# The mask of a local attention: added by VectorE in the score banks instead of by two bfloat16 products on TensorE

## The diff under test

The two products that wrote the mask are left out, and the score products start their part of the banks themselves. A product of one column is put ahead of them. VectorE, in `centre`, adds the mask (now float32, spread over heads) to both banks in place, and waits for that before it takes the maxima.

```diff
-        mask32 = sb("mask32", [P, TT, HD])
-        mask = sb("mask", [P, TT, HD], BF16)
+        mask = sb("mask", [P, TT, HD])
...
-                for odd in range(2):
-                    nc.tensor.matmul(score[:, odd, :], identb[:, :], mask[:, t:t + 1, :].to_broadcast([P, PAIRS, HD]),
-                                     start=True, stop=False, skip_group_check=True)
+                nc.tensor.matmul(score[:, 0, 0:1], identb[:, :], identb[:, 0:1], start=True, stop=True)
                 for pair in range(PAIRS):
...
                             last = nc.tensor.matmul(score[w * WIN:(w + 1) * WIN, odd, pair * HD:(pair + 1) * HD],
                                                     qT[r, t, pair, w * WIN:(w + 1) * WIN], keys,
-                                                    start=False, stop=True, skip_group_check=True)
+                                                    start=True, stop=True)
...
                 dve.wait_ge(scored.sem, scored.at(tau, 1))
                 s = score.rearrange("p b (a e) -> p b a e", e=HD)
+                open_keys = mask[:, t:t + 1, :].unsqueeze(1).to_broadcast([P, 2, PAIRS, HD])
+                nc.vector.tensor_tensor(s, s, open_keys, ALU.add).then_inc(masked.sem, 1)
+                dve.wait_ge(masked.sem, masked.at(tau, 1))
                 nc.vector.tensor_reduce(mx[:, t, :, :], s, AX.X, ALU.max).then_inc(maxed.sem, 1)
```

More of the change, by code:

```diff
@@ L850, in transformer_stage @@
         v_done, v_kept, pv_done = ev("v_done"), ev("v_kept"), ev("pv_done", 2)
-        scored, maxed, centred, exped, den_sum, den_inv, prob_ready, o_copied, out_done, z_added = (
-            ev(n) for n in "scored maxed centred exped den_sum den_inv prob_ready o_copied out_done z_added".split())
+        scored, masked, maxed, centred, exped, den_sum, den_inv, prob_ready, o_copied, out_done, z_added = (
+            ev(n) for n in "scored masked maxed centred exped den_sum den_inv prob_ready o_copied out_done z_added".split())
         ln_stats, ln_moments, ln_logged, ln_rstd, xn_centred, xn_ready = (
@@ L862, in _ @@
             sp.dma_start(base[:, :, :, :], d["rope"]).then_inc(consts, 16)
-            sp.dma_start(mask32[:, :, :], d["local_mask"]).then_inc(consts, 16)
+            sp.dma_start(mask[:, :, :], d["local_mask"]).then_inc(consts, 16)
             for l in range(DEPTH):
@@ L1244, in _ @@
             pe.wait_ge(zeroed, 5)
-            pe.wait_ge(masks_ready, 5)
+            pe.wait_ge(masks_ready, 4)
             turn_input(0, 0)
@@ L1360, in _ @@
         def _(dve):
-            for e in (roped, summed, clamped, maxed, centred, den_sum, den_inv, z_added, ln_stats, ln_moments,
+            for e in (roped, summed, clamped, masked, maxed, centred, den_sum, den_inv, z_added, ln_stats, ln_moments,
                       gated, y_added):
@@ L1364, in _ @@
             dve.wait_ge(consts, 32)
-            nc.vector.tensor_copy(mask[:, :, :], mask32[:, :, :]).then_inc(masks_ready, 1)
             nc.vector.tensor_copy(identb[:, :], k.ident[:, :]).then_inc(masks_ready, 1)
```

## What the kernel has to compute

```python
def local_attention(q, k, v):                      # windows of w = 32
    ...
    bk2, bv2 = (look(bk), look(bv))                # the window before and this one: 64 keys
    mask = (it < jb) | (it > jb + w) | (jb == -1)
    sim = jnp.einsum('bhwie,bhwje->bhwij', bq, bk2) * QK_SCALE
    sim = jnp.where(mask, -jnp.finfo(sim.dtype).max, sim)
    attn = jax.nn.softmax(sim, -1)
    out = jnp.einsum('bhwij,bhwje->bhwie', attn, bv2)
```

## The kernel as it stood

| | |
|---|---|
| time, median of 3 | 4871.99 us (4866.45 to 4878.07) |
| the profiled execution's own time | 4863.11 us |
| its span | 4861.4 us |
| TensorE busy (products) | 4421.3 us, 91% |
| VectorE busy | 3153.7 us, 65% |
| ScalarE busy | 2729.3 us, 56% |
| GpSimd busy | 2625.0 us, 54% |
| 1000 to 2000 us: TensorE, VectorE, ScalarE, GpSimd busy | 969.57, 690.30, 606.23, 619.30 us |
| 1000 to 2000 us: granted TensorE clock | 0.99 |

### Profiler output for the unedited kernel

How to read it: one execution, slowest core, us unless ns; L and a number is a source line. 1 busy time by engine, 2 the same in 40 slices (tenths; PEclk the granted TensorE clock), 3 DMA queues, 4 the chain that set the end, 5 groups by cost and what they waited for, 6 DMA issues and landing times. The chain is left out here.

```text
span 4861.4 us, 165534 instructions
## 1 busy us (share of the span) xinstructions
PE 4421.3 (91%) x72708; PEld 2877.1 (59%) x72708; DVE 3153.7 (65%) x4106; ACT 2729.3 (56%) x3932; POOL 2625.0 (54%) x1465
## 2 busy tenths in 40 slices
PE   7489999999999999999999999999957999788868
PEld 5256666666666666666666666666634554344435
DVE  3477776767667676677666666667633333699964
ACT  4256665666566666656656665656632343577733
POOL 0266666666566665666656665666622111577742
PEclk8699999999999999999999999999987898899989
DMA  2100001000100001100010001100010000211100
GB/s 54 51 11 18 17 20 37 25 15 20 28 26 22 20 17 32 27 20 18 22 33 23 19 17 33 28 18 16 19 38 12 5 4 1 93 79 77 70 16 16
DMA packets 186590, 136.07 MB, mean 28 GB/s; under 512 B 122410, under 2 KB 172595, under 8 KB 183795
## 3 DMA queue, kind: packets, MB, share of 16 engines
q1 hardware_dynamic: 185843, 125.10, 8.6%
HBM read 68.51 MB, written 4.03 MB: 15 GB/s over the span
## 5 line engine op out<-in xcount | busy, mean ns | idle before, releaser
L1005 POOL TENSOR_TENSOR tf_qk<-tf_qk,tf_rot 128x1024 f32<-128x1024 f32 x384 | 908.7, 2366 | 1214.4 <-DVE tf_rot L1388 1214.4
L1071 PE MATMUL tf_psum<-tf_Wqkv,tf_xsT 128*128 128x512 f32 x1536 | 747.7, 610 | 66.2 <-issue 44.6
L1012 POOL TENSOR_TENSOR tf_qk<-tf_qk,tf_rn 128x1024 f32<-128x1024 f32 x384 | 724.2, 1912 | 55.3 <-ACT tf_rn L1271 55.3
L1264 ACT ACTIVATE tf_sq<-tf_psum 128x1024 f32<-128x1024 f32 x384 | 393.4, 1024 | 530.7 <-DVE tf_rot L1388 530.7
L1384 DVE TENSOR_TENSOR tf_qk<-tf_psum,tf_table 128x1024 f32<-128x1024 f32 x384 | 467.4, 1217 | 263.2 <-PE tf_psum L1071 262.6
L1144 PE MATMUL tf_psum<-tf_probT,tf_V 32*64 32x64 f32 (+1 forms) x27648 | 493.5, 219 | 7.2 <-issue 6.6
L1071 PEld LDWEIGHTS tf_psum<-tf_Wqkv,tf_xsT 128*128 128x128 f32 x1536 | 274.0, 194 | 349.0 <-issue 338.6
L1394 DVE TENSOR_REDUCE tf_ss<-tf_sq 128x16 f32<-128x1024 f32 x384 | 457.5, 1191 | 21.8 <-ACT tf_sq L1264 21.8
L1144 PEld LDWEIGHTS tf_psum<-tf_probT,tf_V 32*64 32x64 f32 x27648 | 442.8, 133 | 45.8 <-issue 41.0
L1388 DVE TENSOR_TENSOR tf_rot<-tf_psum,tf_table 128x1024 f32<-128x1024 f32 x384 | 465.8, 1213 | 0.0
L1053 PE MATMUL tf_psum<-ident,tf_qk 128*128 128x128 f32 x3072 | 409.5, 276 | 3.4 <-ACT tf_qT L1283 2.4
(11 more groups left out here) (313 smaller groups left out, 7542.0 us busy)
## 6 DMA issues: line engine op xcount, KB each, us to landing
mb_Csb<-mb_kept SPq DMA_DIRECT2D x16, 2048.0 KB, 7.1
tf_zr<-z SPq DMA_DIRECT2D x96, 128.0 KB, 2.7
z<-tf_z SPq DMA_DIRECT2D x48, 256.0 KB, 2.5
tf_Wqkv<-in_Wqkv_split SPq DMA_DIRECT2D x18, 512.0 KB, 3.7
tf_zu<-z SPq DMA_DIRECT2D x97, 64.0 KB
tf_zu<-z SPq DMA_DIRECT2D x97, 63.5 KB
tf_zsh<-tf_z SPq DMA_DIRECT2D x96, 64.0 KB
tf_zsh<-tf_z SPq DMA_DIRECT2D x96, 63.5 KB
```

What stands on the lines that cost most here:

```text
L1005: nc.gpsimd.tensor_tensor(v, v, rot[:, kind, :], ALU.add).then_inc(added.sem, 1)
L1012: nc.gpsimd.tensor_tensor(v, v, rn[:, t, HEADS * kind:HEADS * (kind + 1)].unsqueeze(2) .to_broadcast([P, HEADS, HD]), ALU.mult).then_inc(n ...
L1071: last = nc.tensor.matmul(proj[:, half, :], xsT[:, step.unit(0), WIN + t * P:WIN + (t + 1) * P], Wqkv[:, c:c + 512], start=True, stop=True)
L1264: nc.scalar.activation(sq[:, kind, :], flat2(proj), ACT.Square).then_inc(squared.sem, 1)
```

## Timing with the edit

The kernel now needs 0.93% more time.

| | before | after |
|---|---|---|
| time, median | 4872.96 us (4866.45 to 4878.07, 4 runs) | 4917.47 us (4914.87 to 4921.30, 4 runs) |
| ratio | | 1.0093, 95% interval 1.0075 to 1.0110 |
| the profiled execution's own time | 4863.11 us | 4914.87 us |
| its span | 4861.4 us | 4913.1 us |
| transformer stage (first q projection to the last start on its PSUM tile) | 3394.0 us | 3440.9 us |

What follows compares the result with a forecast made beforehand. The prediction took TensorE to set the transformer's pace, except where another engine must answer first. Step changes of -0.42, -0.1, 0 and +1.6 us gave about +1.1 us a group, +53 us over 48 groups: 4922 us, range 4855 to 4960.

Steps and rivals of the forecast that it cites:

- TensorE sets the pace, and the mask products are worth 0.42 us a step to it: In the transformer, dropping the mask products saves TensorE 0.42 us a step, 81 us in 192 steps, if nothing else gives way.
- The added pass takes 1.22 us: On VectorE, one pass over the two banks, shaped like the centring, takes 1.22 us; nothing behind it can start sooner.
- With `ff` 3 TensorE already waits twice: In the `ff` 3 step TensorE already waits 0.24 us for the last gate and 0.38 us for the output addition.
- With `ff` 3 the delay passes through the gate and the addition, +1.6 us: In the `ff` 3 step the gate starts 1.25 us later, or 1.65 us with the previous step's delay; the step loses 1.6 us.
- the 0.4 us that `ff` 2 was to hand on: Delay from the step before `ff` 3, making its gate start 1.65 us later instead of 1.25 us.
- With `ff` 2 the gain goes into the wait for ScalarE's copy of the output: With `ff` 2 the rope of k and ScalarE's output copy come about 1 us later; the step's net change is 0.
- with `ff` 1 nearly so: With `ff` 1 the same as with `ff` 2, a little milder: a net of -0.1 us.
- With `ff` 0 the whole 0.42 us is kept: Only in the `ff` 0 step is TensorE's gain kept, -0.42 us.
- The sum: Four steps of -0.42, -0.1, 0 and +1.6 us make about +1.1 us; 48 such groups make +53 us.
- The way to the other side: ScalarE and gate slack take the delay: three steps keep 0.42 us, the fourth loses 0.8; about 4850 us; chance faster 0.20.

## Review

### Why the prediction was right, and where it was off

The prediction was 4922 us, slower, in a range of 4855 to 4960; measured were 4917.47 us. The main cause is the one it named: in one step of four (`ff` 3, the last of the four over which the feed-forward part is spread) VectorE's 1.22 us pass stands ahead of the last feed-forward gate and of the output addition, and TensorE waits for both there, 45.0 and 36.7 us in all where it was 3.0 and 18.0. With the pass in that step alone the kernel took 4926.13 us (1.0129 of the kernel before); with the pass in the other three steps alone 4867.98 us (1.0009); and with the gate and the addition moved ahead in VectorE's order, and the whole pass kept, 4834.75 us (0.9939). Some of its steps missed: the gate's wait was misread, the gain of the other three steps went elsewhere than foretold, and the loss of the step with `ff` 3 was put too high. The total came close in part because these errors have opposite signs.

- **TensorE sets the pace, and the mask products are worth 0.42 us a step to it.** Right. From the mask to the scores the timeline went from 0.53 to 0.09 us, and with the mask left out altogether the kernel took 4791.81 us, 72 us less, where 60 were expected.
- **The added pass takes 1.22 us.** Right: 1222 ns, 192 times. The Trainium skill, page "VectorE: DVE Perf Modes", section "The perf-mode tier table", has this operation at the lowest tier, one element a cycle, when an operand lies in PSUM; from 1024 elements at the page's 0.96 GHz an estimate is 1.07 us, and the trace has 1.22.
- **With `ff` 3 TensorE already waits twice, for the gate by 0.24 us and for the addition by 0.38 us.** Right for the addition, wrong for the gate. The 0.24 us are the usual distance between two weight loads, and in the median step the gate ended 0.54 us ahead of the first product that needs it. So the gate had some slack, and the addition had none.
- **With `ff` 3 the delay passes through the gate and the addition, +1.6 us.** Right in mechanism, too large in size: +1.17 us a step, 1.27 in the median step, which is one pass. The gate starts 8.05 instead of 6.76 us after the q projection, so one pass later, and nothing more is handed on by the step before; the 0.4 us that `ff` 2 was to hand on came to 0.19, and lie in `ff` 2 itself. Of the gate's delay 0.81 us reach TensorE's output projection (8.84 instead of 8.03 us). The addition starts one pass later too (12.09 instead of 10.81), as VectorE needs the same 4.04 to 4.05 us from the gate to it, and the products that apply the probabilities come right behind it (12.52 instead of 11.23). So the loss of the step is the addition's delay, and the wait for the gate lies inside it. Gate and addition were moved ahead together only; what the gate is worth by itself is not shown.
- **With `ff` 2 the gain goes into the wait for ScalarE's copy of the output, which ends later because the rope of k does; with `ff` 1 nearly so.** The net was near (+0.19 and -0.21 us against 0 and -0.1), but with `ff` 2 the first wait was another: TensorE's turning of k waits for the copy of q (28.8 us in all, nearly all of it with `ff` 0 and `ff` 2, where it was 1.2 us), which stands in ScalarE's order behind the exponential, and that waits for VectorE's centred scores (248.3 us in all, where it was 64.6). This step of the prediction missed. With the copy of q put ahead of the exponential its wait fell to 2.4 us, and the time stayed at 1.0099 of the kernel before, with 6.5 us less in the transformer: the wait moved on to the copies of k and of the output, the latter being the one foretold. So more than one of ScalarE's answers is late.
- **With `ff` 0 the whole 0.42 us is kept.** Missed: 0.31 us was kept in the mean, most of it in a few steps, and 0.05 in the median step. The same wait for the copy of q stands in 39 of these 47 steps.
- **The sum.** Foretold +1.1 us for four steps; measured -0.31 - 0.21 + 0.19 + 1.17 = +0.84 us, and over the 189 steps +39.6 us. Of the rest of the 46.9 us in the transformer 6.8 lie behind the start of the last q projection.
- **The way to the other side**, that the slack would take the delay, holds in three steps of four only to about zero: with the mask left out they gained 71.7 us, with the pass in them 7.1, so the pass costs there about what the products did. In the fourth the addition had no slack: TensorE waited 0.38 us for it before the change, so here all that was put ahead of it arrived.

The Trainium skill, page "Perfetto Trace Analysis", section "Identifying the Most-Contended Engine", says to optimise the engine with the highest occupancy first, and to judge TensorE's headroom by MFU (the share of its peak that it does) or by the busy time of its weight loads. Here TensorE's products, the highest occupancy of the transformer, got 54.7 us shorter and its weight loads 13.8 us, and the stage took 46.9 us longer. Its section "Optimization Strategy", to find the gaps on that engine and which instruction ends them, agrees with the trace: the gap of 0.38 us ahead of the products that apply the probabilities, ended by the output addition, showed where the work could not be put.

### What to carry to other kernels

Before work is moved off the busiest engine, look for the places where that engine already waits, however briefly, for the engine that is to take it: what is put ahead of those instructions in the other engine's order arrives in full (1.28 us for a pass of 1.22 us), and mean occupancy (VectorE had 35% free) doesn't show it. Check that the gap is one of the products: ahead of a weight load 0.24 us were no wait. If the work has to go there, put the instructions that the busiest engine waits for ahead of it; here that order alone was worth 1.5%, and 0.5% without the moved work. With the order mended, the pass and the products came out alike (0.9939 and 0.9952), so moving the work won nothing clear by itself. When a wait is taken away and the time stays, look for the next answer of the same engine that is late.

### What the runs showed of the hardware

The stage behind the transformer, which no edit touched, did not take the same time in all profiles: from about 471.8 us (the kernel before) to 488.9 us (no mask), with the same products and a granted TensorE clock of 0.87 and 0.84 of full speed, a mean over stretches at 2.4 and at 1.2 GHz. The stretch of that stage in these two profiles, with the columns as above, first before, then without the mask:

```profile
3671.40:4143.20 471.80, 460.19 (x2713) 237.84 (x2713) 160.07 (x221) 164.62 (x270) 78.84 (x128) 0.87 0.01 4
```
```profile
3593.80:4082.70 488.90, 477.35 (x2712) 245.06 (x2713) 160.28 (x221) 164.62 (x270) 78.82 (x128) 0.84 0.01 4
```

TensorE was busy 17 us longer there with the same work, while the other engines' busy times agree. With the pass in `ff` 3 alone the stage took 479.6 us at 0.86. The spans of the two halves in the profiles (+64.3 us with the pass in `ff` 3 alone, +0.6 us with it in the other steps) come to 13.2 us more than the whole change's +51.7 us, and 12.7 us of this lie behind the transformer; the transformer stages add up. What sets the clock there was not tried. A difference of 0.3% in the total is better read from the stage that was edited.

VectorE's passes that wait for the result of the one before start 1.25 to 1.26 us apart (1038.16, 1039.42, 1040.67 in the timeline of the kernel after), though each lasts 1.22 us. The rope's two passes need nothing of each other and start 1.13 us apart (between them VectorE waits for GpSimd alone), as the next rows of the kernel after show:

```profile
1035.90 1.21 DVE L1380 TENSOR_TENSOR tf_qk<-tf_psum,tf_table 128x1024 f32<-128x1024 f32 x1
...
1037.03 1.21 DVE L1384 TENSOR_TENSOR tf_rot<-tf_psum,tf_table 128x1024 f32<-128x1024 f32 x1
```

The medians over the whole kernel after agree (1.26 us 192 times each for the two kinds with the wait, 1.13 us 384 times for the rope), and the gate, which needs nothing of the centring, starts 1.15 us after it (1041.82). So a wait on the engine's own result costs about 0.12 us a pass here.
